# Adjacency loads of 2 MB with two open, and the first layer's select matrices made by ScalarE

**Profile.** How to read it: one execution, slowest core, us unless ns; L and a number is a source line. 1 busy time by engine, 2 the same in 40 slices (tenths; PEclk the granted TensorE clock), 3 DMA queues, 4 the chain that set the end, 5 groups by cost and what they waited for, 6 DMA issues and landing times.

```text
span 362.1 us, 6435 instructions
## 1 busy us (share of the span) xinstructions
PE 209.1 (58%) x2233; PEld 174.4 (48%) x2238; DVE 218.1 (60%) x1094; ACT 121.8 (34%) x301; POOL 140.1 (39%) x148
## 2 busy tenths in 40 slices
PE   6591243358675676745766439533386767769630
PEld 2581141357574565744656328432255546556420
DVE  0220844769999999998898985757033563533330
ACT  3150321332173451732626342416024332343211
POOL 0000026063270632706317054003777777777600
PEclk9995555556557565675855856685698998978965
DMA  6999999999999999999994112000223332333201
GB/s 211 430 396 419 423 427 413 420 422 379 423 416 407 404 396 418 399 404 390 405 416 156 31 31 67 15 17 34 53 51 82 80 79 58 83 80 80 80 0 33
DMA packets 21768, 86.23 MB, mean 238 GB/s; under 512 B 4067, under 2 KB 8676, under 8 KB 13540
## 3 DMA queue, kind: packets, MB, share of 16 engines
q1 hardware_dynamic: 9938, 69.44, 47.0%
q0 software_dynamic: 4608, 9.74, 10.2%
q10 hardware_dynamic: 7186, 6.62, 5.3%
HBM read 79.36 MB, written 6.42 MB: 237 GB/s over the span
## 4 chain that ended last, share of the span: by engine, by line
DMA 54%; POOL 19%; DVE 9%; issue 7%; PE 5%; ACT 2%; SPq 1%; POOLq 0%; DVEq 0%; ACTq 0%
DMA s_ring<-adj_cols 53%; POOL s_ring L375 19%; PE s_ps_att L484 3%; DMA s_ring<-scaled_rows,s_all_idx 1%; DVE s_stats L1039 1%; PE s_ps_seg L563 1%; DVE s_att_exp L1030 1%; DMA scaled_rows<-s_scaled 1%; DVE s_att L1035 1%; SPq L343 1%; DVE s_att L1020 1%; DVE s_att L1012 1%; ACT s_scaled L668 0%; DVE s_att L1017 0%; DVE s_top L814 0%
## 5 line engine op out<-in xcount | busy, mean ns | idle before, releaser
L364 POOL DMA_INDIRECT s_gathered<-table_rows,s_all_idx x72 | 69.4, 964 | 152.1 <-DVE s_all_idx L922 132.6
L375 POOL DMA_INDIRECT s_ring<-scaled_rows,s_all_idx x72 | 70.5, 980 | 49.4 <-DMA scaled_rows<-s_scaled 27.7
L484 PE MATMUL s_ps_att<-s_gathered,s_select 128*128 128x136 f32 x240 | 47.2, 382 | 6.5 <-DVE s_gathered L988 6.5
L401 PE MATMUL s_ps_words<-s_pack_w,s_ring 128*128 128x8 bf16 x1024 | 35.5, 168 | 24.7 <-DMA s_ring<-adj_cols 24.7
L484 PEld LDWEIGHTS s_ps_att<-s_gathered,s_select 128*128 128x128 f32 x240 | 45.8, 287 | 7.2 <-DVE s_select L334 3.6
L401 PEld LDWEIGHTS s_ps_words<-s_pack_w,s_ring 128*128 128x128 bf16 x1024 | 31.9, 103 | 31.5 <-DMA s_ring<-adj_cols 27.7
L584 PE MATMUL s_ps_att<-s_ring 128*128 128x256 f32 (+1 forms) x144 | 32.3, 374 | 22.6 <-DMA s_ring<-scaled_rows,s_all_idx 22.6
L1109 DVE SCALAR_TENSOR_TENSOR s_att<-s_ps_seg,s_dis,s_bias_sb 128x128 f32<-128x128 f32 x32 | 9.0, 345 | 56.7 <-PE s_ps_seg L563 56.7
L584 PEld LDWEIGHTS s_ps_att<-s_ring 128*128 128x128 f32 x144 | 25.5, 204 | 31.2 <-DMA s_ring<-scaled_rows,s_all_idx 28.3
L641 ACT ACTIVATE s_distance<-s_cst,s_off_middle 128x512 f16<-128x512 f32 (+1 forms) x32 | 19.6, 683 | 34.2 <-DVE s_off_middle L858 34.2
L429 PE MATMUL s_ps_edge<-s_row_data,s_spread 128*128 128x26 bf16 x120 | 10.6, 184 | 33.3 <-DVE s_spread L892 33.3
(11 more groups left out here) (168 smaller groups left out, 438.3 us busy)
## 6 DMA issues: line engine op xcount, KB each, us to landing
s_ring<-adj_cols SPq DMA_DIRECT2D x64, 1024.0 KB, 8.4
table_rows<-s_table ACTq DMA_DIRECT2D x4, 544.0 KB, 17.2
s_x_t<-x_cols SPq DMA_DIRECT2D x4, 512.0 KB, 8.5
scaled_rows<-s_scaled ACTq DMA_DIRECT2D x8, 256.0 KB, 5.1
out<-s_result ACTq DMA_DIRECT2D x8, 256.0 KB, 2.4
s_gathered<-table_rows,s_all_idx POOLq DMA_INDIRECT x72
s_ring<-scaled_rows,s_all_idx POOLq DMA_INDIRECT x72, 2.5
s_cst<-consts SPq DMA_DIRECT2D x1, 212.5 KB, 2.7
```

Source lines behind the costliest of these rows:

```text
L364: pool.indirect_dma_start(out=gathered[:, half, c, :], out_offset=None, in_=table_rows, in_offset=bass.IndirectOffsetOnAxis(ap=all_idx[:, ...
L375: pool.indirect_dma_start(out=rows2[:, q, c, :], out_offset=None, in_=scaled_rows, in_offset=bass.IndirectOffsetOnAxis(ap=all_idx[:, q, c: ...
L401: ins = nc.tensor.matmul(ps_words[:, j, w:w + BWORDS], lhsT=values[:, b, j * P:(j + 1) * P, 1], rhs=pack_w[:], start=False, stop=True, ski ...
L484: ins = nc.tensor.matmul(att_out[:, j // 2, j % 2, :], lhsT=select_cols(half, c, j), rhs=gathered[:, half, c, :], start=(c == WINDOW[j][0] ...
```

**Old kernel.**

| what | before |
|---|---|
| time, median of 3 | 362.71 us (361.93 to 363.19) |
| profiled execution: its time, its span | 364.12 us, 362.1 us |
| granted TensorE clock, mean | 0.704 of full speed |
| busy: PE, DVE, ACT, POOL | 209.1, 218.1, 121.8, 140.1 us |
| adjacency loads | 64 of 1024 KB, 8.4 us median from issue to landing |
| queue of the adjacency loads | 9938 packets, 69.44 MB, 47.0% of 16 DMA engines' span |
| share of the last-ended chain: adjacency loads, gathers of layer 1 | 53%, 19% |

**Task.**

```python
# layer 0: attention, 4 heads of 32
mask = (adj + eye) > 0
Wh = (x @ W.T).reshape(n, HEADS, D_K)
e = einsum(Wh, a_l)[:, :, None] + einsum(Wh, a_r).T[None, :, :]
e = where(e >= 0, e, 0.2 * e)
alpha = softmax(where(mask, e, -inf), axis=2)
x = layernorm(x + elu(einsum("nhm,mhd->nhd", alpha, Wh)))
# layer 1: normalised sum over neighbours
A2 = adj + 2 * eye
dis = rsqrt(sum(A2, axis=1))
x = layernorm(x + relu((A2 * dis[:, None] * dis[None, :]) @ x @ W1.T + b))
```

**Modification.** The adjacency is read in 4 loads of 2 MB a panel into a ring of 4 slots (the same bytes), two open. PE's packs are 32 matmuls each instead of 16 and stand at other places in its order. DVE's nine `is_equal` instructions a panel that made the first layer's selects are gone; ACT makes them as relu(1 - |row index - row of the edge|): nine Abs instructions into a new float16 buffer, then one Relu over the whole buffer (128 x 2304). DVE adds one small instruction a panel for the negated rows, and two memsets at the start. `result` now lies in the memory of `gathered`.

```diff
-LOADS = 8
-AHEAD = 3
+LOADS = 4
+AHEAD = 2
...
-                pe.wait_ge(select_ready, CHUNKS * (q + 1))
+                pe.wait_ge(select_ready, q + 1)
...
                 if q < PANELS:
+                    firsts(q)
                     pack(q + 1, 0)
-                    firsts(q)
-                    pack(q + 1, 1)
                     hand_out(q)
                 if q >= 2:
                     turn_x(q - 2)
                 if q < PANELS:
-                    for k in (2, 3):
-                        pack(q + 1, k)
+                    pack(q + 1, 1)
                     turn_starts(q)
-                    pack(q + 1, 4)
...
                     turn_best(q - 1)
-                if q < PANELS:
-                    pack(q + 1, 5)
                 if 1 <= q <= PANELS:
                     turn_back(q - 1)
                 if q < PANELS:
-                    for k in (6, 7):
+                    for k in (2, 3):
                         pack(q + 1, k)
...
+            def off_rows(q):
+                act.wait_ge(minus_ready, q + 1)
+                for c in range(CHUNKS):
+                    lo, hi = TILES_OF[c][0] * P, (TILES_OF[c][-1] + 1) * P
+                    nc.scalar.activation(off_row[:, c, 0:hi - lo], cst[:, C_ROWS + lo:C_ROWS + hi], ACT.Abs,
+                                         bias=minus_row[:, q % 2, c:c + 1]).then_inc(off_row_ready, 1)
+            def selects(q):
+                act.wait_ge(off_row_ready, CHUNKS * q + CHUNKS)
+                wait(act, att_summed, q - 1)
+                nc.scalar.activation(select[:, q % 2, :, :], off_row[:], ACT.Relu, scale=-1.0, bias=eps[:, 3:4])\
+                    .then_inc(select_ready, 1)
...
                     elu_exp(q - 2)
-                    if q != PANELS:
-                        root_var(q - 2)
+                if q < PANELS:
+                    off_rows(q)
+                if q >= 2 and q != PANELS:
+                    root_var(q - 2)
...
                     root_var(q - 2)
+                if q < PANELS:
+                    selects(q)
                 if q + 1 < PANELS:
                     words(q + 1)
...
+                nc.vector.tensor_scalar(minus_row[:, q % 2, :], data[:, :, ROW], -1.0, None, ALU.mult)\
+                    .then_inc(minus_ready, 1)
                 yield
                 settle()
-            def selects(q):
-                for c in range(CHUNKS):
-                    choose(nc.vector, select[:, q % 2, c, :], c, edge_data[:, q % 2, c, ROW:ROW + 1], select_ready)
-                    yield
...
-                    alternate(find(q), chosen)
+                    alternate(find(q))
...
-                    chosen = selects(q)
-                    alternate(normed, scored, later(5, some(chosen, 4)))
+                    alternate(normed, scored)
```

More of the change, by code:

```diff
@@ L142, in in_turn @@
         yield from part
[L145 to L154, removed]
 def sparse_path(nc, flag, table_rows, scaled_rows, consts, line, x_rows, x_cols, adj_cols, w0, w0_t, a_l, a_r, w1_t,
@@ L179, in sparse_path @@
         ones_w = sb("ones_w", [P, P], BF16)
-        eps = sb("eps", [P, 3])
+        eps = sb("eps", [P, 4])
         w0_sb = sb("w0_sb", [D, D])
@@ L244, in sparse_path @@
         select = sb("select", [P, 2, CHUNKS, SPAN * P])
+        off_row = sb("off_row", [P, CHUNKS, SPAN * P], F16)
+        minus_row = sb("minus_row", [P, 2, CHUNKS])
         best = sb("best", [P, CHUNKS + 2, HEADS])
@@ L265, in sparse_path @@
         agg_cols = sb("agg_cols", [P, ROWS])
-        result = sb("result", [P, 2, TILES, D])
+        result = gathered[:].rearrange("p k c d -> p (k c d)")[:, 0:2 * ROWS].rearrange("p (k j d) -> p k j d", k=2,
+                                                                                      j=TILES)
         bad = sb("bad", [P, 3 * BLOCKS + 2 * PANELS])
@@ L304, in sparse_path @@
         vec_score, vec_weight = sem("vec_score"), sem("vec_weight")
-        select_ready = sem("select_ready")
+        select_ready, minus_ready, off_row_ready = sem("select_ready"), sem("minus_ready"), sem("off_row_ready")
         best_ready, best_turned, scanned, seg_back = (sem("best_ready"), sem("best_turned"), sem("scanned"),
@@ L517, in _ @@
                 ins.then_inc(proj_done, 1)
-            pe.wait_ge(set_up, 6)
+            pe.wait_ge(set_up, 8)
             pe.wait_ge(code_ready, 1)
@@ L618, in _ @@
             act.wait_ge(line_saved, 4)
-            act.wait_ge(set_up, 6)
+            act.wait_ge(set_up, 8)
             def words(q):
@@ L758, in _ @@
             nc.vector.memset(eps[:, 2:3], 0.5 - UNIT).then_inc(set_up, 1)
+            nc.vector.memset(eps[:, 3:4], 1.0).then_inc(set_up, 1)
+            nc.vector.memset(off_row[:], 0.0).then_inc(set_up, 1)
             mark, settle = running(dve, vec_setup)
@@ L1070, in judge @@
                 nc.vector.tensor_reduce(bad_row[:], bad[:], AX_X, ALU.add).then_inc(bad_ready, 1)
-            chosen = iter(())
             for q in range(PANELS + 2):
@@ L1082, in _ @@
                     alternate(index(q))
-                    chosen = selects(q)
-                    alternate(normed, scored, later(5, some(chosen, 4)))
+                    alternate(normed, scored)
                 elif q == PANELS:
-                    alternate(chosen)
                     alternate(in_turn(attend(q - 2), later(3, normed)), later(2, scored))
```

**Estimate beforehand.** The prediction took the DMA engines to bound the kernel until the last load lands near 194.4 us, with DVE close behind. Its sum was 362.7 - 2.0 + 0.1, rounded to 361.0 us, range 357.8 to 364.0 us.

**Outcome.** The kernel now needs 2.2% more time.

| what | before | after |
|---|---|---|
| time, median | 362.36 us (4 runs, 361.93 to 363.19) | 370.5 us (4 runs, 369.05 to 373.06) |
| ratio after / before | | 1.0215, 95% interval 1.0171 to 1.0259 |
| profiled execution: its time, its span | 364.12 us, 362.1 us | 369.05 us, 367.0 us |
| busy: PE, DVE, ACT, POOL | 209.1, 218.1, 121.8, 140.1 us | 208.7, 205.7, 164.3, 139.9 us |
| queue of the adjacency loads | 9938 packets | 5330 packets |

The kernel became slower, by about 8 us of median. The two profiled executions differ by only 4.9 us; that of before took 1.8 us more than its kernel's median and that of after 1.5 us less, so the traces show the place and the mechanism and the medians the size.

The account below looks back on a forecast made before the run.

Parts of the forecast that it names:

- The DMA engines bind until the last load lands near 194 us: Adjacency loads: DMA engines, share 1.01, set the pace until 194.4 us; taking 23.2 us of selects off DVE buys only room.
- The strongest way to a slower time: Loads gain nothing; Relu and Abs lengthen each step, overtaking the loads by 0.3 us a panel: 364.5 us; slower, chance 0.24.
- Half as many transfers gain 1%, 2.0 us: During the loads: half as many transfers and completions shorten them by an estimated 1%, 2 us of 190.
- DVE is close behind the loads: At the last panel: DVE turned to its words 0.32 us after it ran dry, so it nearly sets the pace.
- delay the variance by 0.4 us: On ACT before the variance: nine Abs, 3.4 us, mostly fit in 4.30 us of idle time, leaving 0.4 us delay.
- delays the words by 0.9 us: On ACT after the exponential: the 2.3 us Relu moves the words from 195.04 to near 195.9 us, 0.9 us late.
- After the loads it all cancels to 0.1 us: After the loads: Abs +0.4, Relu +0.9, five selects leaving the last find -1.2, about 0.1 us.
- Layer 1 does not change: Layer 1's stage, from 249.7 us: paced by gathers that do not change, so no change in time.

**Why the prediction was wrong.**

The main cause: the loads' packets grew from 8 to 16 KB, and the stores of the gather table, on another queue, got one packet through for each packet of a load. One load packet took 611 ns instead of 309, the stores ran for 42.7 us instead of 24.4, the first gather started at 66.4 us instead of 51.3, and the kernel went from 362.4 to 370.5 us. With the 2 MB loads kept but their packets back at 8 KB it took 362.76 us; with the old loads and the stores cut into packets of half the size it took 369.42 us.

- *The DMA engines bind until the last load lands near 194 us, and larger loads act on the loads alone, which half as many transfers can only shorten.* This is the step that failed. What larger loads do to the other transfers on the same engines was put at nothing, without a reason. The table stores had 3 us to spare before the first gather's indices were ready, and landed 18 us later. The strongest way to a slower time that the prediction named was one in which the loads gain nothing and ACT's work lengthens the steps; the real one was not among them.
- *Half as many transfers gain 1%, 2.0 us.* A packet did become cheaper by about that: 611 ns for 16 KB against 2 x 309 = 618 ns, 1.1%. It reached neither the rate of the loads nor the end. With nothing beside them the loads moved 426 GB/s before and 427 after, and 422 to 430 in the other four kernels, a spread that hides one per cent; and from the third panel on the loads no longer set the pace: SyncE waited 61.7 us for PE to free slots. The term of -2.0 us was worth nothing.
- *DVE is close behind the loads.* Right, and it is why the delay stayed. From the third panel's search to the last panel's, a step takes 22.8 to 22.9 us where the loads set it, and 22.5 to 22.8 us in the three kernels in which the chain runs through DVE and ACT. So a lag of 9.1 us at the third panel was still 7.7 us at the last: the slack is 0.3 us a step.
- *Nine Abs take 3.4 us, mostly in ACT's idle time, and delay the variance by 0.4 us; the Relu takes 2.3 us and delays the words by 0.9 us.* The prices were right (3.38 and 2.20 us), the place of the Abs was not: they wait for DVE's negated rows, and in the changed kernel all 3.38 us lie on the chain that ended last. So does most of the Relu, as the words start 2.0 us after the exponential ends. The 0.9 us was also mis-added: the exponential's end at 193.2 us plus 2.3 us gives 195.5 us, 0.5 us late, and 0.9 us only with the 0.4 us of the Abs in it, which the sum counts again. None of this is the loss: with the 2 MB loads the step is 22.5 us when DVE makes the selects and 22.6 us when ACT does, and with ACT's selects alone, on the old loads, the kernel took 361.67 us, ratio 0.9986 (0.9955 to 1.0017): no difference.
- *After the loads it all cancels to 0.1 us.* This is not settled. In the traces the stretch from the last panel's search to layer 1's first gather fell from 53.9 to 51.4 us. That DVE's relief from the selects gave this back is not shown: with the selects still on DVE the stretch was 54.0 us (202.47 to 256.47) with the 2 MB loads and 51.9 us (202.16 to 254.07) with the stores in half packets; with the selects on ACT it was 52.9 us (194.68 to 247.59) on the old loads and 53.3 us (196.15 to 249.44) with 2 MB loads in 8 KB packets.
- *Layer 1 does not change.* It held: 112.4 and 112.2 us.

The terms add up to 360.8 us (362.7 - 2.0 + 0.1), which the forecast rounded to 361.0 us; the difference plays no part in the miss.

The profiled executions differ by 4.9 us and the medians by about 8. Where the other 3 us lie can't be read from one trace each and stays open. In the kernel with 2 MB loads alone the profiled execution took 371.55 us, with its first gather at 65.95 us and its last search at 202.47 us, hardly other than in the changed kernel: the delay at the start is the same there.

**What to carry to other kernels.**

When a long stream of loads keeps the DMA engines busy beside small stores that something waits for, the stores take about their packet count per engine times the sum of both packet times (here that came out 4 to 8% above the measured stretches): enlarging the stream's contiguous rows lengthens it, and so does cutting the stores' rows. Before loads are made larger, look for the transfer with the least margin beside them, here 3 us, and compare what an early delay costs with the slack of a steady step. The size of a transfer and that of its packets can be chosen apart, as a second place in the destination for half of each row did here.

**What the runs showed of the hardware.**

- Two hardware queues on the same DMA engines shared them by packets, not by bytes: 1024 packets of 2176 bytes passed beside 968 packets of 8 KB in 24.4 us, and beside 972 of 16 KB in 42.7 us. They took turns singly: the gap found most often between two store packets' starts was that of one store packet and one load packet, 390 to 400 ns and 690 to 700 ns.
- A load packet of 16 KB took 611 ns and one of 8 KB 309 ns, 26.8 and 26.5 GB/s for each engine; a store packet of 2176 bytes took 88 ns and one of 1088 bytes 48 ns.
- An issuing engine can be held at a DMA issue. With eight stores in place of four behind each other, ACT's longest issue of a store took 4.9 us instead of 0.39 us; what held it was not tested:

```profile
L616 ACTq DMA_DIRECT2D table_rows<-s_table x8: 366/530/4892, 18.4 to 29.6; - x8
...
DMA to landing us min/median/max: 8.6/21.9/35.5
```
